# Earlier sums of squares, two-tensor unpacking of codes, and a new order of side jobs in a latent-attention and MLP layer

## What was changed

The product that sums the squares of the three small weights is issued before the second half's transposes, and the one for the three large weights before the key rope products instead of between them. VectorE evicts the second half's transposes before it waits for the first powers instead of after. The query latent projection of the second half is issued after the first query jobs instead of before the first key jobs. In `spread` the two mask-and-shift instructions take the shift amount from a broadcast tensor (filled by two memsets) and so have two tensor inputs instead of one. The lists of steps are new: key and query projections of the last groups, most of their row maxima, the weight splits and the value copies stand at other steps, and the last weight transposes stand later.

```diff
--- before.py
+++ after.py
@@ -64,6 +64,7 @@
         WO = sb("WO", [128, 2, E])
         RAW = sb("RAW", [128, 2, 512], I32)
         BITS = sb("BITS", [128, 512], I32)
+        SHIFT = sb("SHIFT", [128, 2], I32)
         DQ = sb("DQ", [128, 2, 1024])
         ident = sb("ident", [128, 128])
         identb = sb("identb", [128, 128], BF16)
@@ -282,26 +283,26 @@
         FIRST_VALUES = [1, 4]
         FIRST_KEYS = [6, 8]
         LOAD_STEP = 10
-        JOB_STEPS = [0, 0, 0, 0, 0, 0, 0, 0, 0, 0, 0, 0, 11, 12, 13, 15, 19, 19, 26, 26, 27, 31, 33,
-            35, 63, 67, 67, 68, 69, 71, 71, 75, 77, 78, 79, 83, 103, 111, 111, 112, 114, 115, 118,
-            119, 119, 123, 124, 127]
-        QHI_STEPS = [0, 0, 0, 1, 19, 27, 35, 36, 74, 75, 79, 84, 116, 120, 125, 128]
-        UNIT_STEPS = [0, 0, 0, 0, 0, 0, 0, 0, 0, 0, 0, 2, 2, 2, 2, 2, 3, 3, 3, 3, 3, 4, 5, 6, 7, 7,
-            7, 7, 8, 8, 9, 9, 9, 10, 10, 10, 10, 11, 32, 33, 36, 36, 37, 38, 38, 39, 39, 39, 39, 41,
-            41, 43, 43, 43, 45, 45, 46, 46, 47, 48, 48, 49, 49, 50, 50, 51, 51, 51, 52, 52, 54, 55,
-            56, 57, 58, 58, 80, 80, 81, 81, 81, 81, 81, 82, 82, 83, 83, 85, 85, 86, 90, 91, 91, 92,
-            92, 92, 93, 94, 95, 96, 96, 99, 99, 99, 100, 101, 101, 102, 102, 103, 105, 105, 107,
-            107, 124, 125, 126, 127, 128, 129, 129, 130, 130, 131, 131, 132, 135, 135, 136, 136,
-            136, 136, 136, 137, 139, 139, 142, 142, 144, 145, 146, 147, 148, 149, 150, 153, 153,
-            153, 153, 154, 154, 154]
-        SHIFT_STEPS = [0, 14, 44, 60, 87, 110, 132, 156]
-        VALUE_STEPS = [2, 3]
-        SPLIT_STEPS = [0, 2, 4, 5, 7, 7]
-        SCALE_STEPS = [18, 20, 22]
-        SPREAD_STEPS = [40, 51, 86, 95, 131, 139, 145, 147, 155, 159, 165, 168]
-        DEQUANT_STEPS = [44, 56, 89, 103, 133, 141, 147, 156, 157, 159, 161, 171]
-        WJOB_STEPS = [49, 54, 58, 59, 108, 111, 115, 117, 146, 147, 147, 156, 156, 158, 159, 159,
-            163, 164, 167, 170, 171, 173, 175, 178]
+        JOB_STEPS = [0, 0, 0, 0, 0, 0, 0, 0, 0, 0, 0, 0, 12, 15, 15, 19, 19, 21, 23, 25, 27, 30, 31,
+            35, 57, 60, 63, 64, 67, 67, 68, 69, 71, 73, 75, 76, 103, 107, 107, 111, 112, 114, 115,
+            117, 119, 120, 121, 123]
+        QHI_STEPS = [0, 0, 0, 0, 21, 26, 32, 36, 67, 71, 76, 79, 114, 118, 124, 128]
+        UNIT_STEPS = [0, 0, 0, 0, 0, 0, 0, 0, 0, 0, 0, 0, 0, 1, 1, 1, 1, 1, 2, 3, 3, 3, 3, 3, 3, 4,
+            5, 5, 6, 6, 7, 7, 8, 9, 9, 10, 10, 11, 31, 34, 35, 35, 36, 36, 37, 38, 38, 39, 40, 41,
+            41, 46, 47, 47, 47, 47, 47, 48, 48, 48, 49, 50, 50, 50, 51, 51, 51, 51, 51, 53, 56, 56,
+            57, 58, 58, 59, 74, 75, 77, 77, 79, 79, 79, 80, 80, 80, 81, 83, 83, 83, 84, 84, 85, 86,
+            87, 90, 91, 94, 95, 96, 97, 98, 98, 99, 99, 99, 100, 100, 101, 102, 103, 104, 105, 106,
+            122, 123, 123, 124, 124, 125, 125, 126, 126, 127, 127, 128, 130, 131, 131, 133, 133,
+            134, 135, 136, 136, 136, 137, 138, 142, 144, 145, 145, 145, 146, 150, 150, 150, 152,
+            152, 153, 155, 155]
+        SHIFT_STEPS = [0, 12, 46, 61, 92, 108, 135, 157]
+        VALUE_STEPS = [0, 0]
+        SPLIT_STEPS = [0, 0, 0, 0, 0, 5]
+        SCALE_STEPS = [18, 20, 23]
+        SPREAD_STEPS = [39, 51, 83, 93, 132, 139, 146, 148, 157, 163, 167, 170]
+        DEQUANT_STEPS = [40, 52, 88, 101, 132, 145, 149, 154, 159, 162, 163, 173]
+        WJOB_STEPS = [54, 55, 59, 59, 106, 115, 117, 119, 147, 148, 148, 157, 157, 159, 159, 160,
+            163, 164, 171, 174, 175, 178, 187, 191]
         assert len(JOB_STEPS) == 6 * GROUPS and len(UNIT_STEPS) == len(UNITS)
 
         def at(steps, t, first=0):
@@ -1041,21 +1042,20 @@
             columns(0)
             pe.wait_ge(ld_w, 48)
             latent(0, 0)
-            columns(1)
             pe.wait_ge(s_sq, 3)
             nc.tensor.matmul(bank(7, 3), ones[:, :], NF[:, 0:3], start=True, stop=True)\
                 .then_inc(s_nsum, 1)
+            columns(1)
             latent(1, 0)
             pe.wait_ge(s_kr2, 4)
             pe.wait_ge(s_xt2, 2)
-            key_rope(0)
             pe.wait_ge(s_sq, 6)
             for i, c in ((3, 4), (4, 4), (5, 5)):
                 mm = nc.tensor.matmul(PS[:, 7, c:c + 1], ones[:, :], NF[:, i:i + 1],
                                       start=i != 4, stop=i != 3)
             mm.then_inc(s_nsum, 1)
+            key_rope(0)
             key_rope(1)
-            latent(0, 1)
 
             def aux_free(use):
 
@@ -1300,6 +1300,7 @@
             qjob("S", 1)
             pe.wait_ge(s_rs, 1)
             qjob("N", 1)
+            latent(0, 1)
             latent(1, 1)
             pe.wait_ge(s_const, 12)
             for u in range(UNITS_UPTO[0]):
@@ -1416,6 +1417,8 @@
                     V_.tensor_scalar(XN[:, b, :], X[:, b, :], mv[:, b, 0:1], rs[:, b:b + 1],
                                      ALU.subtract, ALU.mult).then_inc(s_xn, 1)
 
+            for i in range(2):
+                link(V_.memset(SHIFT[:, i:i + 1], (9, 12)[i]))
             row_stats(0)
             row_factors(0)
             row_stats(1)
@@ -1434,11 +1437,11 @@
             rows(2)
             dve.wait_ge(s_nsum, 1)
             V_.tensor_scalar(SUM1, bank(7, 3), 1e-20, None, ALU.max).then_inc(s_st, 1)
-            dve.wait_ge(s_pow, 4)
-            V_.tensor_scalar(nrm[:, 21:23], nrm[:, 10:12], XS, None, ALU.mult).then_inc(s_wf, 1)
             for k in range(2):
                 dve.wait_ge(s_xtp, 3 + k)
                 V_.tensor_copy(xT[1][:, k, :], bank(5 + k)).then_inc(s_xt2, 1)
+            dve.wait_ge(s_pow, 4)
+            V_.tensor_scalar(nrm[:, 21:23], nrm[:, 10:12], XS, None, ALU.mult).then_inc(s_wf, 1)
 
             dve.wait_ge(s_nsum, 2)
             V_.tensor_scalar(SUM2, PS[:, 7, 4:6], 1e-20, None, ALU.max).then_inc(s_st, 1)
@@ -1604,6 +1607,9 @@
                 link(V_.tensor_scalar(tmp2, tmp1, gx[:, 10:11], IS * FS, ALU.mult, ALU.mult))
                 V_.tensor_scalar(CEPS, tmp2, tmp2, EPS, ALU.mult, ALU.mult).then_inc(s_sf, 1)
 
+            def by(i):
+                return SHIFT[:, i:i + 1].broadcast_to([128, 512])
+
             def spread(q, part):
 
                 y, t = CODES[q % 2], BITS[:, :]
@@ -1613,11 +1619,11 @@
                                                  op0=ALU.logical_shift_left, op1=ALU.bitwise_or))
                     if q >= 1:
                         dve.wait_ge(s_bits, q)
-                    link(V_.tensor_scalar(t, y, 0x00070007, 9, ALU.bitwise_and,
-                                          ALU.logical_shift_left))
+                    link(V_.scalar_tensor_tensor(out=t, in0=y, scalar=0x00070007, in1=by(0),
+                                                 op0=ALU.bitwise_and, op1=ALU.logical_shift_left))
                 else:
-                    link(V_.tensor_scalar(y, y, 0x00080008, 12, ALU.bitwise_and,
-                                          ALU.logical_shift_left))
+                    link(V_.scalar_tensor_tensor(out=y, in0=y, scalar=0x00080008, in1=by(1),
+                                                 op0=ALU.bitwise_and, op1=ALU.logical_shift_left))
                     V_.tensor_tensor(y, t, y, ALU.bitwise_or).then_inc(s_bits, 1)
 
             def wlo(j):
```

## The program it belongs to

```python
# attention, 16 heads, x normalized by rows first
c_kv, x_dq = x @ W_dkv, x @ W_dq                       # 1024 x 128
k_rope = rope(x @ W_kr)                                # shared by all heads
q_nope, q_rope = x_dq @ W_qc[h], rope(x_dq @ W_qr[h])  # 64 + 64 per head
k_nope, v = c_kv @ W_uk[h], c_kv @ W_uv[h]
score = q_nope @ k_nope.T + q_rope @ k_rope.T          # causal
out = softmax(score / 4) @ v ... @ W_o
x = x + layernorm(out)
# MLP: codes of 4 bits, a table of 16 values, one scale for 32 values
Wg, Wu, Wd = (table[codes] * scales for each matrix)   # 2048 x 256, 2048 x 256, 256 x 2048
x = x + layernorm((gelu_tanh(xn @ Wg.T) * (xn @ Wu.T)) @ Wd.T)
```

## The kernel as it stood

| | before |
|---|---|
| median of 3 runs | 443.72 us (443.23 to 444.43) |
| the profiled execution's own time | 443.2 us |
| its span in the trace | 441.3 us |
| TensorE (PE) busy | 406.7 us (92%) |
| VectorE (DVE) busy | 301.4 us (68%) |
| ScalarE (ACT) busy | 227.5 us (52%) |
| GpSimd (POOL) busy | 175.2 us (40%) |
| chain that ended last, by engine | PE 67%, DVE 23%, ACT 4% |

### Profiler output for the unedited kernel

How to read it: one execution, slowest core, us unless ns; L and a number is a source line. 1 busy time by engine, 2 the same in 40 slices (tenths; PEclk the granted TensorE clock), 3 DMA queues, 4 the chain that set the end, 5 groups by cost and what they waited for, 6 DMA issues and landing times.

```text
span 441.3 us, 7482 instructions
## 1 busy us (share of the span) xinstructions
PE 406.7 (92%) x2691; PEld 210.1 (48%) x2691; DVE 301.4 (68%) x591; ACT 227.5 (52%) x350; POOL 175.2 (40%) x212
## 2 busy tenths in 40 slices
PE   2887799999999999999999979999999999999992
PEld 1334344334354334454344545554666666556661
DVE  5397799538993279863499978565677765676654
ACT  3554564664357744558545356555434455544451
POOL 3342353245332555245444452452433433244433
PEclk9998999999999999999999989999999999999998
DMA  9945563446012562026620010000000000000001
GB/s 216 234 88 139 123 163 66 107 96 144 26 25 48 138 150 48 1 58 175 150 73 26 25 49 24 2 0 1 2 0 2 0 2 0 1 12 25 12 1 48
DMA packets 37251, 27.61 MB, mean 63 GB/s; under 512 B 16224, under 2 KB 31328, under 8 KB 37216
## 3 DMA queue, kind: packets, MB, share of 16 engines
q1 hardware_dynamic: 32256, 25.57, 24.2%
q10 hardware_dynamic: 4960, 1.57, 1.8%
HBM read 8.26 MB, written 1.05 MB: 21 GB/s over the span
## 4 chain that ended last, share of the span: by engine, by line
PE 67%; DVE 23%; ACT 4%; issue 3%; POOL 1%; DMA 1%; DVEq 0%; ACTq 0%
PE PS L1002 13%; PE PS L1006 12%; PE PS L1004 12%; DVE MXB L1543 9%; PE PS L1357 9%; PE PS L1221 5%; PE PS L1152 4%; PE PS L1186 2%; PE PS L1103 2%; DVE RAW L1612 2%; DVE BITS L1616 1%; ACT PT L873 1%; PE PS L1268 1%; DVE RAW L1621 1%; PE PS L1158 1%
## 5 line engine op out<-in xcount | busy, mean ns | idle before, releaser
L873 ACT ACTIVATE PT<-PS,nrm 128x1024 f32<-128x1024 f32 (+3 forms) x96 | 86.0, 899 | 71.6 <-PE PS L1006 71.3
L1543 DVE TENSOR_REDUCE MXB<-PS 128x1 f32<-128x512 f32 (+3 forms) x152 | 91.2, 655 | 16.5 <-PE PS L1158 13.3
L722 POOL TENSOR_TENSOR QQ<-PT,QQ 128x512 f16<-128x512 f32 x32 | 37.1, 1158 | 84.8 <-ACT QQ L982 84.8
L1002 PE MATMUL PS<-QQ,KK 128*128 128x512 f16 (+3 forms) x192 | 62.7, 329 | 0.0
L1006 PE MATMUL PS<-QQ,KK 128*128 128x512 f16 (+3 forms) x192 | 62.2, 326 | 0.0
L1004 PE MATMUL PS<-QQ,KK 128*128 128x512 f16 (+3 forms) x192 | 62.2, 326 | 0.0
L1152 PE MATMUL PS<-KK,QQ 128*128 128x512 f16 (+3 forms) x192 | 50.9, 330 | 9.1 <-issue 3.0
L676 POOL TENSOR_SCALAR_AFFINE_SELECT PT<-PT 128x256 f32<-128x256 f32 x64 | 28.4, 446 | 68.9 <-ACT PT L873 68.5
L968 ACT ACTIVATE PT<-PS,SM 128x512 f32<-128x512 f32 x32 | 22.0, 687 | 58.7 <-PE PS L1006 58.7
L1357 PE MATMUL PS<-WP,QQ 128*128 128x256 f16 x384 | 47.2, 273 | 0.7 <-ACT QQ L982 0.5
L1357 PEld LDWEIGHTS PS<-WP,QQ 128*128 128x128 f16 x384 | 37.4, 98 | 11.9 <-ACT QQ L982 0.8
(11 more groups left out here) (199 smaller groups left out, 765.2 us busy)
## 6 DMA issues: line engine op xcount, KB each, us to landing
KK<-KST SPq DMA_DIRECT2D x28, 128.0 KB, 2.4
STG<-STG SPq DMA_DIRECT2D x48, 64.0 KB, 2.0
QQ<-QN SPq DMA_DIRECT2D x24, 128.0 KB, 2.3
QQ<-WP SPq DMA_DIRECT2D x24, 128.0 KB, 2.3
KK<-KR SPq DMA_DIRECT2D x8, 256.0 KB, 4.2
QQ<-QN SPq DMA_DIRECT2D x16, 64.0 KB, 2.0
QQ<-WP SPq DMA_DIRECT2D x16, 64.0 KB, 2.0
RAW<-L_ffn_gate_W_packed_dram SPq DMA_DIRECT2D x4, 256.0 KB, 3.3
```

What stands on the lines that cost most here:

```text
L722: nc.gpsimd.tensor_tensor(IH[:, k % 3, 1, :], itr[:, k % 2, :], IH[:, k % 3, 0, :], ALU.subtract).then_inc(m_lo, 1)
L873: nc.scalar.activation(PT[:, k % 2, 2 * p:2 * p + 2, 0:w], PS[:, 2 * p:2 * p + 2, 0:w], ACT.Exp, scale=ESC).then_inc(s_ex, 1)
L1002: nc.tensor.matmul(out_, lhs[0], rhs[0], start=start, stop=False, skip_group_check=not check)
L1543: V_.tensor_reduce(MXB[:, n % 2, part, s, h0:h0 + nh], bank(aux_bank("unit", u), nh * (k1 - k0)).rearrange("p (h t) -> p h t", h=nh), AX.X ...
```

## A guess before measuring

It took the start to be bound by a chain through several engines behind the sums of squares, and the middle by a nearly unbroken TensorE. Sum: 443.7 - 2.2 (start) - 0.5 (order and unpacking) = 441.0 us, range 438.8 to 443.6.

## Timing with the edit

The edit saved 1.0% of the run time.

The changed kernel takes 439.67 us (438.69 to 439.86, 4 runs) where the kernel before takes 444.08 us on the same chip. The ratio is 0.9897, with a 95% interval of 0.9872 to 0.9921: faster by 4.4 us. The forecast was 441.0 us. A few executions were far slower (484 us and more, most at a mean granted clock of 0.66 to 0.85), and medians, ratios and readings leave them out, with them the only trace of the kernel with the start alone.

What follows compares the result with a forecast made beforehand.

Steps and rivals of the forecast that it cites:

- Sums of squares first: Start: cross-partition sums issued ahead of the key rope products come 2.6 us earlier, bringing the chain behind forward; 2.2 us counted.
- the late latent projection ahead of the row maxima: Start: the moved query latent projection may stand before the first maxima and give back part of 2.6 us, leaving 2.2.
- Order and unpacking together: Attention stages: new step order wins only from TensorE's few idle microseconds; with the changed unpacking, a gain of 0.5 us.
- Two-tensor unpacking, 6 us more work for VectorE: Four stages: 24 instructions times 0.25 us add 6 us to VectorE, less 1.6 us for the long mask.
- Most of it falls in VectorE's gaps: Four stages: most of VectorE's added unpacking work, 6 us less 1.6 us, fits where VectorE is idle.
- The way to the other side: Stages: VectorE's extra 4.4 us, crowded maxima and ScalarE's weight splits stall TensorE, 445 us; slower by over 0.3%: chance 0.12.

## Looking back

### Why the forecast came out near and its terms did not

The main cause of the gain is the new step lists, all together. With them alone in the kernel before, the time went from 442.45 to 438.21 us (ratio 0.9903, interval 0.9864 to 0.9943), as much as the whole change brings (0.9897). The other two parts bring no gain that can be measured: the start alone 1.0001, the two-tensor unpacking alone 1.0145.

| what was changed in the kernel before | ratio (95% interval) | first product of scores to MLP, in the trace |
|---|---|---|
| nothing | 1 | 252.3 us |
| everything | 0.9897 (0.9872 to 0.9921) | 249.0 us |
| everything but the unpacking | 0.9894 (0.9842 to 0.9946) | 246.2 us |
| all step lists | 0.9903 (0.9864 to 0.9943) | 247.0 us |
| lists of projections and maxima, without the MLP weights | 0.9975 (0.9948 to 1.0002) | 250.9 us |
| lists of the MLP weights | 1.0169 (1.0120 to 1.0218) | 257.4 us |
| start | 1.0001 (0.9974 to 1.0029) | not read |
| two-tensor unpacking | 1.0145 (1.0084 to 1.0206) | 256.1 us |

Point by point.

**Sums of squares first, 2.6 us at the sums and 2.2 us at the end: this step failed.** The run with the start alone gained nothing (442.69 against 442.45 us), and its interval allows 1.2 us at most. The forecast took it that everything behind the sums moves with them. What held it back first, in the traces, was the clock. TensorE used to fill part of the wait with a set of rope products; now it idles 1.8 to 2.0 us before the sums. Right after, its granted clock was 0.50 (1.2 GHz), and the two sets took 5.35 us where they had taken 1.94 us each, so 1.5 us were given back. The amount of work between the sums and the first key projection did not grow: a set of rope products came in and a latent projection of 1.98 us went out. In a trace of the changed kernel with the old unpacking the sums came 2.4 us earlier than before and the key projection 0.8 us, which is what the 1.5 us leave. The forecast expected the loss in another place, the late latent projection ahead of the row maxima. The first product for the maxima was indeed only 0.15 us earlier there, but that is not where the start ends. The start ends with the first product of scores, which waits for the loads of keys and queries. SyncE issues them one after another from 28.1 to 45.0 us in that trace, and that product, 1.6 us after the last of them, was 1.15 us earlier than before. In the changed kernel's own trace the sums came only 1.1 us earlier, since the load that the squares wait for came later (the second large sum of squares started at 16.25 us, before at 14.93 us; over all traces of this case it started between 14.93 and 16.55 us, whichever kernel ran), and the first product of scores 0.3 us. That the clock fell because of the longer wait was not tried by itself; it fell there in both of the traces read that have the new start, and in none of the five that have the old one.

**Order and unpacking together 0.5 us: this term was mis-sized, and hid two large ones.** The forecast read from a TensorE that is busy 96 of 100 us that the lists have little to win, and netted them against the unpacking. The lists alone are worth 4.2 us. The idle time at stake was not small: it comes to 12.0 us from the first product of scores to the MLP, and with the new lists to 8.7 us. In the traces the stages became 5.3 us shorter (252.3 to 247.0 us). What can be seen of that: the listed waits of TensorE between 60 and 300 us fell from 8.5 to 7.3 us, those ahead of the weight transposes from 3.6 to 0.4 us, while those on the row maxima grew by 1.5 us. The clock has next to no part in it, as both traces have one stretch of about 3.4 us at 1.2 GHz in the stages. The rest, some 4 us, lies in gaps too short for the view of waits and in TensorE's busy time, and its causes were not traced one by one.

**What the lists do is not the sum of their parts.** The lists of projections and maxima alone gave 0.9975, those of the MLP weights alone 1.0169; the product is 1.014, and together they gave 0.990. Alone, the weight lists put four unpacking instructions ahead of row maxima that TensorE was waiting for, 2.12 us at one place, and TensorE's waits rose to 13.4 us. VectorE serves both, in one order, and the steps of one list are right only beside those of the other. The largest stall of the kernel before, 2.4 us behind a mask of 2.02 us at 254 us, can be part of the gain but not all of it. With the projection lists alone a wait of 2.5 us of that kind was still there; with the weight lists added it was 0.4 us, and the time went from 0.9975 to 0.9903 of the old one, about 3 us. That the stall carries those 3 us is not shown, as the weight lists move other work too.

**Two-tensor unpacking, 6 us more work for VectorE, less 1.6 us for the long mask, mostly hidden: half right.** The added work is there (0.43 us became 0.69 us, and 24 instructions of them; with all else, VectorE's busy time rose by 7.6 us). That the long mask would shorten by itself is wrong: with the unpacking alone the mask beside the dequantization took 2.28 us. "Most of it falls in VectorE's gaps" failed in the old order. The unpacking alone cost about 6 us there (1.0145, interval 4 to 9 us) and 3.9 us in its trace, where VectorE had 6.6 us more to do; TensorE's waits ahead of the weight transposes rose from 3.6 to 5.2 us and ahead of the maxima from 2.0 to 3.5 us. In the new order its price is within the noise of the times, and 2.8 us in the traces (246.2 against 249.0 us).

**The way to the other side** that was named, VectorE's extra work and crowded maxima keeping TensorE waiting, for 445 us, is what happened when the unpacking was put in alone (448.27 us). With the new lists it didn't.

So the total was near (441.0 forecast, 439.67 measured) by luck: a term too large by some 2 us and a term too small by some 4 us partly cancel.

What stays open: which entries of the lists carry the gain was not tried, only the two halves. No single stall was taken out by itself. Why the start alone gained nothing in the times, where a trace shows 1.15 us at the first product of scores, was not traced. And whether the changed kernel would be faster still without the two-tensor form rests on one pair of traces.

### What to carry to other kernels

When a product is moved ahead of others on the same engine, the engine may have to wait where those others filled the time: here 1.8 to 2.0 us of waiting were followed by the lower clock, which took back 1.5 of 2.4 us. Follow the chain up to the product that everything waits for, here the first product of scores behind the loads. A schedule of side jobs on a VectorE that is 70% busy is one object: lists that are worth 4 us together cost 6 us here when half of them was taken, so test the whole and don't price an entry by its own row. A cheaper or dearer instruction on that engine has no fixed price either; the same 24 instructions cost about 6 us in one order (3.9 us by the traces) and 2.8 us, read from one pair of traces, in the other.

### What the runs showed of the hardware

- An unpacking instruction of VectorE with its tensors in SBUF that starts during GpSimd's dequantization ends only after that does: 2.02 us (one tensor input, a mask) and 2.02 us (first step) before, 2.06 us with the lists alone, 2.28 us in the two-tensor form, where the same instructions took 0.43 to 0.69 us alone; the dequantization itself takes 1.91 us. Row maxima, which read PSUM, kept their 0.68 us in the same overlaps. The Trainium skill, in "SBUF — State Buffer", section "Who interferes with whom", says that VectorE and GpSimd share a pair of ports: an instruction of VectorE in a two-port mode contends with GpSimd for the pair, which goes to one of them for the whole instruction, and one with two SBUF inputs contends with a GpSimd instruction that reads SBUF. The traces agree for both forms, so giving an instruction a second tensor is no way around the lock, and by the same page's rule that was to be expected.
- TensorE's clock fell to its lower level after 1.8 to 2.0 us of idle time in the start phase: granted clock 1.00 up to the wait ahead of the sums, 0.50 between 21 and 24 us in the changed kernel. The kernel before, with 1.3 us idle at that place, kept 1.00 there. The length of a wait alone does not decide it: 1.83 us of idle time ahead of 36.97 us with the lists alone, and 2.65 us ahead of 261.00 us with the unpacking alone, were followed by a granted clock of 1.00.
- On one chip the time of one and the same kernel went with its mean granted clock: the kernel before took 439.99 us at 0.996, 442.15 us at 0.988 and 444.70 us at 0.984. On another chip it did not: 441.97 us at 0.988 and 445.45 us at 0.992. Single executions 2 us apart are no evidence for a theory here.
- SyncE takes about 0.6 us to issue one load (two in 1.23 us). From about 34 us on it issues the loads of keys and queries one after another, up to 45.0 to 46.4 us. In the five traces where TensorE then waited (1.3 to 2.0 us), the first product of scores came 1.6 us after the last of them was issued.
- A load from memory at the start landed up to 1.6 us apart between executions (the sum of squares behind it started at 14.93 to 16.55 us), which is as large as the gain that was sought there.
